# Cross attention: the copy that fills a score bank is issued ahead of the masked sum of its step

### Which function is being tuned?

```python
scores = jnp.einsum('bhqd,bhkd->bhqk', Q, K) / jnp.sqrt(jnp.float32(D))
scores = scores + adj[None, None, :, :]
scores = jnp.where(mask == 0, jnp.float32(-jnp.inf), scores)
weights = jax.nn.softmax(scores, axis=-1)
out = jnp.einsum('bhqk,bhkd->bhqd', weights, V)
```

### What was edited?

In the step of VectorE the fill is issued ahead of the masked sum; it stood right behind it. The waits of the fill go with it. Nothing else is changed, and the other engines' programs are the same.

```diff
             def dve_steps(dve, b, js, first):
                 for j in js:
                     q, jj, t = j // QU, j % QU, j % QU // QUAD
+                    n = j - 2 * QU + LEAD
+                    if exists(n, first) and fills("DVE", j, n):
+                        dve.wait_ge(exp_done, b * UNITS + n - NST + 1)
+                        dve.wait_ge(bt_done, (b + n // UNITS) * TT + unit(n)[2] + 1)
+                        nc.vector.tensor_copy(bank(n), biasT[:, unit(n)[2]]).then_inc(seeded_d, 1)
                     if j < UNITS:
...
                         nc.vector.tensor_tensor_reduce(out=neg[:, place_of(jj)], in0=sc[:, place_of(jj)], in1=bias[:, t],
                                                        scale=-1.0, scalar=HUGE, op0=ALU.add, op1=ALU.min,
                                                        accum_out=nmax[:, q, m:m + 1]).then_inc(neg_done, 1)
-                    n = j - 2 * QU + LEAD
-                    if exists(n, first) and fills("DVE", j, n):
-                        dve.wait_ge(exp_done, b * UNITS + n - NST + 1)
-                        dve.wait_ge(bt_done, (b + n // UNITS) * TT + unit(n)[2] + 1)
-                        nc.vector.tensor_copy(bank(n), biasT[:, unit(n)[2]]).then_inc(seeded_d, 1)
```

### What did one profiled run look like?

One profiled execution on the slowest core, in us unless ns is written; L12 is line 12 of the kernel. 1 busy time (PEld: TensorE's weight loads), 2 busy tenths in 40 slices (PEclk: granted clock), 3 DMA queues, 4 the chain that ended last, 5 costly groups with the idle time before them and its releaser, 6 DMA issues. The chain is left out here.

```text
span 1885.3 us, 36845 instructions
## 1 busy us (share of the span) xinstructions
PE 1659.8 (88%) x9060; PEld 883.0 (47%) x9061; DVE 1318.5 (70%) x3839; ACT 982.1 (52%) x2081; POOL 649.5 (34%) x927
## 2 busy tenths in 40 slices
PE   4875899999969978999999999858679999999998
PEld 3543455555546642333333333347545455555554
DVE  3665777777627768888888888833455488888884
ACT  1233566766735547989888988823332122222221
POOL 2011122122245413332332432144357255555541
PEclk9996799999989988999999999988789999999999
DMA  3999455555357672433443343157622233333334
GB/s 122 251 278 249 89 107 112 100 105 110 60 163 240 225 216 60 99 86 86 104 101 87 84 104 76 27 176 250 201 77 85 87 51 56 56 56 56 55 50 123
DMA packets 357974, 222.28 MB, mean 118 GB/s; under 512 B 219573, under 2 KB 333502, under 8 KB 357822
## 3 DMA queue, kind: packets, MB, share of 16 engines
q1 hardware_dynamic: 328070, 153.17, 32.1%
q0 software_dynamic: 28032, 66.61, 15.3%
q10 hardware_dynamic: 1792, 1.57, 0.4%
HBM read 142.82 MB, written 80.81 MB: 119 GB/s over the span
## 5 line engine op out<-in xcount | busy, mean ns | idle before, releaser
L891 DVE CUSTOM_DVE_ANT_0 xa_neg<-xa_sc,kx_bias 128x512 f32<-128x512 f32 x512 | 338.1, 686 | 82.2 <-PE xa_sc L829 78.8
L946 ACT ACTIVATE xa_pT<-xa_st 128x512 f32<-128x512 f32 x512 | 295.1, 605 | 49.0 <-PE xa_st L852 46.9
L1213 DVE CUSTOM_DVE_ANT_0 sa_neg<-sa_sc,kf_causal 128x128 f32<-128x128 f32 (+3 forms) x512 | 232.1, 489 | 75.4 <-PE sa_sc L1135 67.2
L2162 PE MATMUL ff_hp<-xk_w,ff_xgT 128*128 x576 | 259.1, 593 | 0.0
L1248 ACT ACTIVATE sa_pT<-sa_ring 128x512 f32<-128x512 f32 (+3 forms) x512 | 201.5, 444 | 103.4 <-PE sa_ring L1174 94.3
L852 PE MATMUL xa_st<-hx_qs,hx_ks 99*128 99x512 bf16 x512 | 198.0, 391 | 36.1 <-DVE xa_st L898 30.5
L829 PE MATMUL xa_sc<-hx_ks,hx_qs 96*128 96x512 bf16 x512 | 205.8, 405 | 19.6 <-DVE xa_nmax L891 10.3
L937 ACT COPY xa_st<-xa_biasT 128x512 f32<-128x512 f32 x338 | 206.4, 611 | 0.0
L1135 PE MATMUL sa_sc<-hs_ks,hs_qs 96*128 96x128 bf16 (+3 forms) x512 | 155.9, 317 | 9.3 <-PEq L80 7.4
L2162 PEld LDWEIGHTS ff_hp<-xk_w,ff_xgT 128*128 128x128 f32 x576 | 103.9, 190 | 103.2 <-issue 103.2
L2077 POOL DMA_INDIRECT scratch_x<-ff_ysb,ff_tok x72 | 115.4, 1603 | 95.0 <-DVE ff_ysb L2336 81.6
(11 more groups left out here) (258 smaller groups left out, 3036.9 us busy)
## 6 DMA issues: line engine op xcount, KB each, us to landing
scratch_qkv<-ps_qkv SPq DMA_DIRECT2D x32, 384.0 KB, 3.3
scratch_parts<-ps_parts POOLq DMA_DIRECT2D x28, 384.0 KB, 3.9
scratch_parts<-pc_parts POOLq DMA_DIRECT2D x28, 384.0 KB, 2.7
ps_src<-scratch_qkv SPq DMA_DIRECT2D x64, 128.0 KB, 4.4
kx_mask<-in_mask_Bx1xSxS_ik_dram SPq DMA_DIRECT2D x8, 1024.0 KB, 5.3
rt_raw<-in_L_ffn_w_dram SPq DMA_DIRECT2D x16, 512.0 KB, 5.3
hx_qs<-scratch_parts SPq DMA_DIRECT2D x32, 192.0 KB, 2.9
hx_qs<-scratch_parts SPq DMA_DIRECT2D x96, 64.0 KB, 2.7
```

The lines of the kernel that those rows point to most:

```text
L891: nc.vector.tensor_tensor_reduce(out=neg[:, place_of(jj)], in0=sc[:, place_of(jj)], in1=bias[:, t], scale=-1.0, scalar=HUGE, op0=ALU.add, ...
L946: nc.scalar.activation(pT[:, iq % 2, h, kt], bank(i), ACT.Exp).then_inc(exp_done, 1)
L1213: nc.vector.tensor_tensor_reduce(out=neg[:, j % NSC, 0:W], in0=sc[:, j % NSC, 0:W], in1=k["causal"][:, t, 0:W], scale=-1.0, scalar=HUGE, o ...
L2162: last = nc.tensor.matmul(hp[:, qq % 2, n], xgT[:, qq, c_], of_expert(k["w13"], e)[:, n, c_], start=c_ == 0, stop=c_ == DK - 1)
```

### What were the times without the change?

| | |
|---|---|
| time, median of 3 runs | 1890.17 us (1885.48 to 1892.46) |
| the profiled execution: its time, its span | 1886.86 us, 1885.3 us |
| fills by VectorE (L898) | 86, from 724.9 to 1224.3 us, median 690 ns |
| 970 to 1040 us (cross attention), busy of 70 us | PE 64.37, DVE 58.86, ACT 63.06 |
| masked sums (L891), whole span | 512, 338.1 us busy, 82.2 us idle before them |
| exponentials (L946), whole span | 512, 295.1 us busy, 49.0 us idle before them |

### What happened to the run time?

The kernel now needs 1.3% less time.

The kernel after takes 1865.74 us (median of 4 runs, 1862.83 to 1866.8), beside 1890.89 us before in the same comparison: ratio 0.987, 95% interval 0.9846 to 0.9893. It is faster, by 25 us. A second comparison gave 0.9883 (0.9862 to 0.9905).

A forecast was written before the change was run, and what follows sets the result against it. No engine was taken as full; a chain passing between engines, twice a group through a VectorE fill, bounds cross attention. 0.25 plus 0.13 us over 30 groups made 11 us; 9 us off 1890 gave 1881 us, range 1872 to 1891.

The forecast's parts named there:

- Step 5: Cross attention, VectorE idle 0.48 us before the masked sum: the fill uses that hole, gaining 0.25 us a group.
- the delay of the masked sum behind the fill: At step 5 the masked sum starts later, at about 1015.2 instead of 1015.10, holding L829 back by 0.1 us.
- Step 13: No hole; fill 0.6 us earlier, L852 loses its 0.83 us wait, but masked sums limit the gain to about 0.13 us.
- ScalarE does not hold the gain back: Forecast: ScalarE, nearly without a gap from step 2 to 11, holds back part of the first gain; 9 us taken, not 11.
- The two terms of the chain: Gains at steps 5 and 13 of each cross attention group: 0.25 and about 0.13 us, 0.38 us together, 11 us over 30 groups.
- The way to the other side: Fill reaches VectorE's head before its bank is freed; the masked sum waits too, 0.3 us a group, kernel about 1900 us.

### Why was the prediction wrong?

The measured cause: of the 24.1 us that cross attention lost, about 11 us are the fill of step 5 (30 groups at 0.37 us), about 11 us are seven falls of TensorE's clock that no longer come (at 1.57 us each), and about 2.5 us are the fill of step 13 (7.5 batches at 0.32 us). Here a fill is VectorE's copy of the bias into a score bank, and a batch is four groups of 16 steps. Measured one behind the other, from the first to the last exponential of cross attention: three extra matmuls a group, which took the falls away and left the order alone, gave 12.5 us (eight falls, with one ahead of the steady part), moving the fill of step 5 as well gave 9.6 us more, and moving the fill of step 13 too gave 2.6 us more. The time was forecast at 1881 us, 9 us less than before, and came out at 1865.74 us, 25 us less.

- **The step that failed: the prediction had no term for TensorE's clock.** It worked out the chain as if the clock were the same before and after, and from a group of about 15.6 us, while the four groups of a batch were 15.51, 15.63, 17.10 and 16.46 us long, the third with a fall of the clock in it. Before, it was at half for 3.4 us once in each batch, behind the stretch at the end of a group where TensorE waited 0.83 us for the fill of step 13. The change shortens that wait to 0.22 us; in the same 3.6 us of the group TensorE is then busy 2.75 us, not 2.34 us, and from 760 to 1180 us the mean clock went from 0.97 to 1.00. With the order of before and three extra matmuls in that wait, which only write the same scores again, the falls were gone, cross attention took 12.5 us less and the kernel 0.9929 of before (0.9906 to 0.9952), though a group without a fall kept its length of 15.51 us. A sign of the falls stood in the profile before: ScalarE's longest wait for the score matmul was 1.9 us, and the seven of over 0.9 us in the steady part each followed a fall; after the change the longest is 0.9 us. The Trainium skill, in "TensorE: Matmul & The Clock Gate", section "A second HAM failure mode: psum-queue depth-cycling", says of another kernel that its matmul engine idled briefly between groups of matmuls, and often enough for the clock to swing between half and full. The trace here agrees: in the stretch of 3.7 us ahead of the fall no matmul waited longer than 0.83 us. The Trainium skill, same page, section "HAM oscillation — how this bites in real kernels", counts what a low clock costs as half of its time; that gives an estimate of 1.7 us for 3.4 us, and 1.57 us was measured.
- **Step 5: the mechanism was right, the size was short.** The forecast was that the fill uses VectorE's hole of 0.48 us and that 0.25 us a group are gained. It does, and with this fill moved alone a group without a fall went from 15.51 to 15.14 us, by 0.37 us. The term that was off is the delay of the masked sum behind the fill, forecast to hold TensorE's next score matmul back by 0.1 us; it held it back by 0.03 us; rounding down, to 0.25 us, did the rest. The matmul on the filled bank then followed 0.22 us behind it, as said.
- **Step 13: right in what limits it, too high in what is left.** The forecast gave 0.13 us in every group. With this fill moved alone, two of the four groups of a batch stayed as they were, and the others gained 0.13 and 0.18 us, 0.08 us a group in the mean. In the first two, a matmul of the next group waits for the masked sum of step 15, which the swap does not move. The forecast was read from one group, and that was one of those that gain.
- **ScalarE does not hold the gain back.** The forecast took 2 of 11 us off because ScalarE works nearly without a gap. With three extra matmuls a group in both, so that no fall of the clock disturbs the comparison, moving the fill of step 5 made a batch 1.50 us shorter, four times 0.375 us, so nothing was held back. The two terms of the chain together were 13.5 us where 9 us had been forecast, which the range would still have held; the clock's 11 us are what took the time out of it.
- **The way to the other side did not come.** The masked sum was not held up by a fill waiting for its bank: in the whole kernel VectorE waited 1.6 us, three times, ahead of these fills (1.1 us, twice, before).

Not shown is why, before, the clock fell in only one group out of four: TensorE was busy just as long, 2.34 of 3.60 us, in the same steps of the group ahead, from 1005.9 us on, and no fall followed. Nor is it shown why moving the fill of step 5 alone made the falls more.

### What carries over to other kernels?

An operation that stands behind a wait can move ahead of it if its own inputs are there: look for the hole first, since the swap at the hole gave 0.37 us a group and the one without a hole 0.08 us. Where a wait of TensorE is shortened, read its granted clock in windows of a few microseconds around it; if the clock falls behind such waits, price each fall by the longer group beside an undisturbed one. A chain read from one group of a loop holds for that group alone: take the lengths of all of them first.

### What did the runs show of the hardware?

TensorE's clock fell to half for 3.4 us though TensorE had been busy some two thirds of the time before it (2.44 of 3.70 us), with no wait of a matmul over 0.83 us in that stretch. Three more matmuls at that place, in each group, took the falls away and made the kernel faster by 0.7%; in cross attention, where they stand, it was 12.5 us. And a change that shortened the chain elsewhere, the fill of step 5 moved alone, raised the number of falls between 760 and 1180 us from 7 to 10, which took back about 5 of 11 us.
